# A four-layer convolution chain on one core: the second group's last layer norm by pairs, its input on 64x64 tiles, group statistics by one matmul, the last reciprocals on ACT

## The diff under test

- The eight attention images: the hand-written lists of PE, DVE and ACT get another order. `prepare()` moves behind group_stats(0), exps(6) before queries1(0), exps(7) and exps(9) before values1(0) and values1(1), and more of the kind.
- Group statistics: one matmul gives the averages twice (four columns); DVE subtracts the channel's own mean and minus epsilon from the first two of them and keeps the others. mv is ten columns wide; POOL clears it and puts minus epsilon into it, in place of epsgn. The table pairdiff goes from pack p1.
- Hex attention: `weights(gr)` is split. DVE keeps the sum (`exp_totals`) and the multiplication; the reciprocal is exp(-ln(sum)) on ACT (`inverse_totals`). cast(0) goes before head_sums(3), and parts of the products move around. One more keep_busy.
- The tail: the input of the second layer norm (centre_normed, feed_forward2) is written as four 64x64 and, for each h, four 128x64 matmuls of 256 columns, in the layout of D_IN (now D_HALF), so that the odd pairs' images come back to their own halves; the host no longer swaps them. The second norm of group 1 is taken pair by pair (n = 3 and 4, 256 columns each): feed_forward2 of group 1 does pair 0 first, then pair 1. Two chunks of conv2 and the first of conv3 use other banks. layer_norm(1) moves before relu_ff(0, 1) on DVE, relu_ff(0, 0) before log_variance(1) on ACT, norm_weights before squares(0).

The diff, its core; the hand-written lists are set to the left, and declarations and renamings are left out:

```diff
...
-D_IN = [psum[:, 4:6, 0:TOK], psum[:, 6:8, 0:TOK]]
-VARIANCE = [psum[:, 4:6, TOK:2 * TOK], psum[:, 6:8, TOK:2 * TOK], bank[6], bank[7]]
-D_OUT = bank[4:6]
+D_HALF = [psum[:, 4:6, 0:TOK], psum[:, 6:8, 0:TOK]]
+VARIANCE = [psum[:, 4:6, TOK:2 * TOK], psum[:, 6:8, TOK:2 * TOK]]
...
-RESULTS = [(bank[5], slice(0, 512))] + \
+RESULTS = [(bank[7], slice(0, 512))] + \
...
-CONV2_BANKS = [bank[4], bank[6], bank[0], bank[1]]
+CONV2_BANKS = [bank[4], bank[5], bank[0], bank[1]]
...
-def ln_input(n):
-    return D_IN[n] if n < GROUPS else D_OUT[n - GROUPS]
-def halves_like(ap, n):
-    return ap.rearrange("p (a b) -> p a b", b=TOK) if n < GROUPS else ap
+LN_STEPS = 2 * GROUPS + 1
+def ln_part(n):
+    return n % 2 if n < 3 else 1, slice(0, 2) if n < 3 else slice(n - 3, n - 2)
+def by_pair(ap):
+    return ap.rearrange("p (a b) -> p a b", b=TOK)
...
-    g.memset(epsgn[:, :], 0.0).then_inc(pool_step, 1)
+    g.memset(flat(mv[:, :, :]), 0.0).then_inc(pool_step, 1)
...
-    g.memset(epsgn[:, 1:2], EPS_GN).then_inc(eps_ready, 1)
+    g.memset(mv[:, :, 2:3], -EPS_GN).then_inc(eps_ready, 1)
...
+    def inverse_totals(gr):
+        act.wait_ge(hex_total, gr + 1)
+        s.activation(slog[:, gr, :], ssum[:, gr, :], ACT.Ln).then_inc(hex_log, 1)
+        act.wait_ge(hex_log, gr + 1)
+        s.activation(srec[:, gr, :], slog[:, gr, :], ACT.Exp, scale=-1.0).then_inc(hex_inverse, 1)
...
             act.wait_ge(d_ps, n - 1)
-            act.wait_ge(var_ps, n - 1)
-        s.activation(halves_like(sq[:, n % 2, :], n), ln_input(n), ACT.Square, bias=prep2t[:, 256 + n // 2:257 + n // 2])\
+            act.wait_ge(var_ps, min(n - 1, 2))
+        b, pairs = ln_part(n)
+        bias = 256 + (n >= GROUPS)
+        s.activation(by_pair(sq[:, b, :])[:, pairs, :], D_HALF[b][:, pairs, :], ACT.Square, bias=prep2t[:, bias:bias + 1])\
             .then_inc(sq_sb, 1)
...
         act.wait_ge(var_ps, n + 1)
-        s.activation(halves_like(lnv[:, n % 2, :], n), VARIANCE[n], ACT.Ln, bias=epsln[:, :]).then_inc(lnv_sb, 1)
+        b, pairs = ln_part(n)
+        s.activation(by_pair(lnv[:, b, :])[:, pairs, :], VARIANCE[b][:, pairs, :], ACT.Ln, bias=epsln[:, :])\
+            .then_inc(lnv_sb, 1)
...
         if n >= 2:
-            act.wait_ge(xhat_sb, n - 1)
-        s.activation(rstd[:, n % 2, :], lnv[:, n % 2, :], ACT.Exp, scale=-0.5).then_inc(rstd_sb, 1)
+            act.wait_ge(xhat_sb, min(n - 1, 2))
+        b, pairs = ln_part(n)
+        s.activation(by_pair(rstd[:, b, :])[:, pairs, :], by_pair(lnv[:, b, :])[:, pairs, :], ACT.Exp, scale=-0.5)\
+            .then_inc(rstd_sb, 1)
...
 act.wait_ge(consts, 1)
 queries0(0)
 exps(0)
+exps(1)
 queries0(1)
-exps(1)
+copy_probT(0)
 exps(2)
-copy_probT(0)
+copy_probT(1)
 exps(3)
-prepared_act()
-copy_probT(1)
 copy_probT(2)
 exps(4)
+exps(5)
 copy_probT(3)
-exps(5)
+prepared_act()
+exps(6)
 copy_probT(4)
 queries1(0)
 copy_probT(5)
 keys1(0)
+exps(7)
 values1(0)
-exps(6)
-exps(7)
+copy_probT(6)
+queries1(1)
 keys1(1)
-queries1(1)
-copy_probT(6)
 exps(8)
-values1(1)
 copy_probT(7)
 exps(9)
+values1(1)
 exps(10)
+copy_probT(8)
 queries1(2)
-copy_probT(8)
 keys1(2)
+copy_probT(9)
 values1(2)
-copy_probT(9)
 exps(11)
 copy_probT(10)
-exps(12)
 queries1(3)
 keys1(3)
+exps(12)
 copy_probT(11)
 values1(3)
 exps(13)
+exps(14)
 copy_probT(12)
-exps(14)
-exps(15)
 queries2(0)
 keys2(0)
 copy_probT(13)
+exps(15)
 values2(0)
 values2(1)
 queries2(1)
 keys2(1)
 copy_probT(14)
 queries2(2)
+values2(2)
+copy_probT(15)
 keys2(2)
-copy_probT(15)
 queries2(3)
-keys2(3)
-values2(2)
 hex_exps(0)
 values2(3)
+keys2(3)
+batch_norm_rows()
+inverse_totals(0)
 prepared2()
-batch_norm_rows()
 hex_exps(1)
+norm_weights()
+inverse_totals(1)
 squares(0)
-norm_weights()
 log_variance(0)
 inverse_std(0)
 squares(1)
+relu_ff(0, 0)
 log_variance(1)
-relu_ff(0, 0)
 inverse_std(1)
 relu_ff(0, 1)
+relu_ff(1, 0)
 squares(2)
+relu_ff(1, 1)
 log_variance(2)
-relu_ff(1, 0)
-relu_ff(1, 1)
 inverse_std(2)
 squares(3)
-conv1_out(0)
+squares(4)
 log_variance(3)
 inverse_std(3)
+conv1_out(0)
+log_variance(4)
+inverse_std(4)
 conv1_out(1)
 conv2_out(0)
 conv2_out(1)
...
         done(v.bn_stats(bnst[:, j, :], yT[:, j, :]))
-        v.bn_aggr(mv[:, j, :], bnst[:, j, :]).then_inc(stats_sb, 1)
+        dve.wait_ge(eps_ready, 1)
+        v.bn_aggr(mv[:, j, 0:2], bnst[:, j, :]).then_inc(stats_sb, 1)
...
         dve.wait_ge(gstats_ps, j + 1)
-        dve.wait_ge(eps_ready, 1)
-        n = 4 if j == 1 else 3
-        v.tensor_tensor(gmv[:, j, 0:n], O_BANK[:, 0:n], epsgn[:, 0:n], ALU.add).then_inc(gstats_sb, 1)
+        n = 5 if j == 1 else 4
+        v.tensor_tensor(gmv[:, j, 0:n], O_BANK[:, 0:n], mv[:, j, 0:2 * n:2], ALU.subtract).then_inc(gstats_sb, 1)
         dve.wait_ge(gstats_sb, j + 1)
-        v.scalar_tensor_tensor(out=gvar[:, j:j + 1], in0=gmv[:, j, 2:3], scalar=gmv[:, j, 2:3],
+        v.scalar_tensor_tensor(out=gvar[:, j:j + 1], in0=gmv[:, j, 0:1], scalar=gmv[:, j, 0:1],
                                in1=gmv[:, j, 1:2], op0=ALU.mult, op1=ALU.add).then_inc(gvar_ready, 1)
...
         dve.wait_ge(grs_ready, j + 1)
-        v.tensor_scalar(hT[:, j, :], yT[:, j, :], gmv[:, j, 0:1], grs[:, j:j + 1],
+        v.tensor_scalar(hT[:, j, :], yT[:, j, :], gmv[:, j, 2:3], grs[:, j:j + 1],
                         ALU.subtract, ALU.mult).then_inc(h_ready, 1)
...
+    def exp_totals(gr):
+        dve.wait_ge(hex_exp, gr + 1)
+        v.tensor_reduce(ssum[:, gr, :], sexp[:, gr, :, :].rearrange("p k n -> p n k"), AX.X, ALU.add)\
+            .then_inc(hex_total, 1)
     def weights(gr):
-        dve.wait_ge(hex_exp, gr + 1)
-        done(v.tensor_reduce(ssum[:, :], sexp[:, gr, :, :].rearrange("p k n -> p n k"), AX.X, ALU.add))
-        done(v.reciprocal(srec[:, gr, :], ssum[:, :]))
+        dve.wait_ge(hex_inverse, gr + 1)
         v.tensor_tensor(att[:, gr, :, :], sexp[:, gr, :, :], rep(srec[:, gr, :], NB), ALU.mult)\
...
         dve.wait_ge(rstd_sb, n + 1)
-        v.scalar_tensor_tensor(out=halves_like(xhat[:, n, :], n), in0=ln_input(n),
-                               scalar=prep2t[:, 256 + n // 2:257 + n // 2],
-                               in1=halves_like(rstd[:, n % 2, :], n), op0=ALU.add, op1=ALU.mult).then_inc(xhat_sb, 1)
+        b, pairs = ln_part(n)
+        bias = 256 + (n >= GROUPS)
+        v.scalar_tensor_tensor(out=by_pair(xhat[:, min(n, 3), :])[:, pairs, :], in0=D_HALF[b][:, pairs, :],
+                               scalar=prep2t[:, bias:bias + 1],
+                               in1=by_pair(rstd[:, b, :])[:, pairs, :], op0=ALU.add, op1=ALU.mult).then_inc(xhat_sb, 1)
...
 maxes(2)
 normalise(0)
 keys0(1)
-maxes(3)
 normalise(1)
 values0(0)
+maxes(3)
 normalise(2)
-normalise(3)
 maxes(4)
 maxes(5)
-values0(1)
+normalise(3)
 residual(0)
 stats(0)
+maxes(6)
 normalise(4)
 group_variance(0)
+values0(1)
 normalise(5)
 group_norm(0)
 residual(1)
 stats(1)
-maxes(6)
+maxes(7)
 group_variance(1)
-maxes(7)
+normalise(6)
 group_norm(1)
+normalise(7)
 residual(2)
-normalise(6)
 stats(2)
 maxes(8)
-normalise(7)
 maxes(9)
 group_variance(2)
 normalise(8)
+maxes(10)
 group_norm(2)
-maxes(10)
+normalise(9)
 residual(3)
 stats(3)
-normalise(9)
+maxes(11)
+group_variance(3)
 normalise(10)
-group_variance(3)
-maxes(11)
 group_norm(3)
+normalise(11)
 maxes(12)
-normalise(11)
-normalise(12)
 residual(4)
 maxes(13)
+normalise(12)
 maxes(14)
 maxes(15)
 normalise(13)
 residual(5)
 normalise(14)
+key_products(0, (0, 1, 2))
+residual(6)
 normalise(15)
-key_products(0, (0, 1))
-residual(6)
-key_products(0, (2,))
 key_products(1, (0, 1, 2))
-key_products(2, (0, 1))
+key_products(2, (0,))
 residual(7)
+key_products(2, (1,))
+shifted_scores(0)
 key_products(2, (2,))
-shifted_scores(0)
-key_products(3, (0, 1, 2))
+exp_totals(0)
+key_products(3, (0,))
 weights(0)
+key_products(3, (1, 2))
+weighted_values(0, 0)
 shifted_scores(1)
-weighted_values(0, 0)
-weighted_values(0, 1)
+weighted_values(0, 1, (0, 1))
+exp_totals(1)
+weighted_values(0, 1, (2,))
 weighted_values(1, 0, (0, 1))
 weights(1)
 weighted_values(1, 0, (2,))
...
 weighted_values(3, 1)
 layer_norm(0)
 relu_ff(0, 0)
+layer_norm(1)
 relu_ff(0, 1)
 conv_weights()
-layer_norm(1)
 relu_ff(1, 0)
 relu_ff(1, 1)
 layer_norm(2)
 conv1_out(0)
 layer_norm(3)
+layer_norm(4)
 conv1_out(1)
 conv2_out(0)
 conv2_out(1)
...
-            mm(O_BANK[:, 3:4], wvo1[:, 0:128], col("L1_conv_gn_bias"), start=True, stop=True)
-        mm(O_BANK[:, 0:2], table["pairavg"], mv[:, j, :], start=True, stop=True)
-        mm(O_BANK[:, 2:3], table["pairdiff"], mv[:, j, 0:1], start=True, stop=True)\
+            mm(O_BANK[:, 4:5], wvo1[:, 0:128], col("L1_conv_gn_bias"), start=True, stop=True)
+        mm(O_BANK[:, 0:4].rearrange("p (a b) -> p a b", b=2), table["pairavg"], rep(mv[:, j, 0:2], 2),
+           start=True, stop=True)\
...
-        if n < GROUPS:
-            for i in range(2):
-                ins = mm(VARIANCE[n][:, i, :], table["mean64"], sq[:, n, TOK * i:TOK * i + TOK],
-                         start=True, stop=True)
-        else:
```

(66 more changed lines are left out.)

## The computation

```python
# L0: attention over the 256 tokens of an image, no scaling
q = relu(x @ wq + bq); k = relu(x @ wk + bk); v = x @ wv + bv      # q, k have 8 channels
y = softmax(q k^T) v + x
# L1: group norm (32 groups of 2 channels over an image), attention with 64 channels
h = group_norm(y); z = softmax(q1 k1^T / 8) v1 @ Wo + bo + y
# L2: hexagonal attention (8 heads of 8, 7 neighbours), layer norm, feed forward, layer norm
a = attention(q, k[7 neighbours], v[7 neighbours]) @ out_w + out_b
s = layernorm(z + a); x2 = layernorm(s + relu(s @ w1^T + b1) @ w2^T + b2)
# L3: 1x1 conv to 128 channels, batch norm, relu, grouped 3x3 conv (32 groups of 4),
#     batch norm, relu, 1x1 conv back to 64 channels, residual, relu
```

## Baseline

| what | us |
|---|---|
| median of 3 runs | 106.84 |
| lowest, highest | 106.37, 108.24 |
| the profiled execution, its time | 106.36 |
| its span, first to last instruction | 104.5 |
| PE, DVE, ACT, POOL busy in it | 92.9, 68.5, 54.9, 26.5 |

### Profiler output for the unedited kernel

One profiled execution on the slowest core, in us unless ns is written; L12 is line 12 of the kernel. 1 busy time (PEld: TensorE's weight loads), 2 busy tenths in 40 slices (PEclk: granted clock), 3 DMA queues, 4 the chain that ended last, 5 costly groups with the idle time before them and its releaser, 6 DMA issues.

```text
span 104.5 us, 2331 instructions
## 1 busy us (share of the span) xinstructions
PE 92.9 (89%) x884; PEld 49.4 (47%) x884; DVE 68.5 (66%) x165; ACT 54.9 (53%) x146; POOL 26.5 (25%) x50
## 2 busy tenths in 40 slices
PE   6959999999899989899996849898999998999950
PEld 3536776466647565352733414353323221577420
DVE  2019998988889679999999999944444422201270
ACT  1316969299999999881732000362925372201260
POOL 7969100440203800000000828860000202000000
PEclk9999999999999999999999999999999999999999
DMA  2993000000000000000000000000000000000005
GB/s 66 259 373 155 0 0 0 6 0 3 3 0 0 6 0 0 0 0 6 0 0 0 0 0 6 0 0 0 0 0 0 3 6 3 0 6 6 0 0 201
DMA packets 1595, 2.90 MB, mean 28 GB/s; under 512 B 176, under 2 KB 1200, under 8 KB 1584
## 3 DMA queue, kind: packets, MB, share of 16 engines
q1 hardware_dynamic: 1152, 2.09, 5.9%
q10 hardware_dynamic: 432, 0.67, 1.9%
HBM read 2.23 MB, written 0.52 MB: 26 GB/s over the span
## 4 chain that ended last, share of the span: by engine, by line
PE 58%; ACT 15%; DVE 12%; POOL 6%; issue 5%; ACTq 0%; POOLq 0%; DVEq 0%
PE psum L1215 10%; ACT prob L444 6%; PE psum L951 6%; PE psum L940 5%; PE psum L1179 4%; PE psum L1099 4%; PE psum L1194 4%; PE psum L971 3%; PE psum L1135 3%; DVE qkprod L749 2%; POOL pads L353 2%; PE psum L1161 2%; PE psum L1208 2%; DVE ffh L265 2%; PE psum L1165 2%
## 5 line engine op out<-in xcount | busy, mean ns | idle before, releaser
L444 ACT ACTIVATE prob<-psum,nmax 128x256 f32<-128x256 f32 x32 | 14.9, 481 | 2.1 <-DVE nmax L677 1.9
L677 DVE TENSOR_REDUCE nmax<-psum 128x2 f32<-128x512 f32 x16 | 10.6, 681 | 2.4 <-PE psum L940 2.4
L1215 PE MATMUL psum<-pads,ctaps 32*32 32x512 f32 x288 | 12.0, 595 | 0.0
L451 ACT ACTIVATE probT<-psum 128x512 f32<-128x512 f32 x16 | 9.7, 604 | 1.8 <-PE psum L951 1.4
L951 PE MATMUL psum<-pv,probn 128*128 128x128 f32 x64 | 10.4, 285 | 0.1
L686 DVE TENSOR_SCALAR probn<-prob,rrec 128x256 f32<-128x256 f32 x32 | 10.0, 355 | 0.6
L522 ACT ACTIVATE sq<-psum,prep2t 128x512 f32<-128x512 f32 x4 | 2.7, 687 | 13.4 <-PE psum L1136 10.1
L940 PE MATMUL psum<-k,q 32*128 32x256 f32 (+1 forms) x64 | 8.1, 400 | 1.5 <-ACT q L437 1.1
L1215 PEld LDWEIGHTS psum<-pads,ctaps 32*32 32x32 f32 x288 | 6.6, 103 | 5.1 <-issue 2.2
L951 PEld LDWEIGHTS psum<-pv,probn 128*128 128x128 f32 x64 | 6.9, 143 | 4.3 <-issue 3.4
L971 PE MATMUL psum<-probT,v 128*64 128x256 f32 x64 | 8.7, 392 | 0.1
(11 more groups left out here) (171 smaller groups left out, 194.0 us busy)
## 6 DMA issues: line engine op xcount, KB each, us to landing
p<-in_p SPq DMA_DIRECT2D x1, 1012.5 KB, 7.3
xT<-in_xT SPq DMA_DIRECT2D x4, 128.0 KB, 4.1
p<-in_p ACTq DMA_DIRECT2D x1, 448.0 KB, 5.4
out_dram<-xT SPq DMA_DIRECT2D x1, 256.0 KB, 2.1
out_dram<-xT SPq DMA_DIRECT2D x2, 128.0 KB, 2.0
pv<-in_pv ACTq DMA_DIRECT2D x1, 128.0 KB, 3.1
p<-in_p ACTq DMA_DIRECT2D x1, 74.5 KB, 3.0
```

Of the source, the lines that this page charges most:

```text
L444: s.activation(prob[:, n % 3, b, :], S_BANK[n % 4][:, b * TOK:(b + 1) * TOK], ACT.Exp, bias=nmax[:, n, b:b + 1], accum_out=rsum[:, n, b:b ...
L451: s.activation(flat(probT[:, n % 4, :, :]), T_BANK, ACT.Copy).then_inc(probT_sb, 1)
L677: v.tensor_reduce(nmax[:, n, :], S_BANK[n % 4].rearrange("p (b m) -> p b m", b=BLK), AX.X, ALU.max, negate=True).then_inc(max_ready, 1)
L1215: ins = mm(CONV2_BANKS[c][32 * q:32 * q + 32, :], ctaps[own, t, :], pads[own, c, :, ty:ty + SIDE, tx:tx + SIDE], start=t == 0, stop=t == T ...
```

## A guess before measuring

Hand-offs among PE, DVE and ACT were taken to bound the attention steps, DVE the hex attention, PE the tail. Gains of 0.9, 1.18 and 0.55 summed to 2.6 us, from median 106.84 to 104.2 us; range 102.9 to 106.4.

## On the chip

The runs of before that stand beside those of after have their median at 106.61.

A forecast was written before the change was run, and what follows sets the result against it.

The forecast's parts named there:

- The order, 0.9: Eight attention images: the new order of PE, DVE and ACT lists was to gain 0.9 us, bounds -0.95 to 1.34.
- the sign that I had set: ACT at 18 to 21 us: idle time under 0.8 us would show the new attention order working.
- The walk: Attention steps: queues of PE, DVE and ACT followed step by step; DVE's last instruction before key products 0.7 us ahead.
- Group statistics, 0 beside the walk: Attention's group statistics: one matmul of one column goes, four times; counted inside the walk, nothing added.
- The reciprocals, 1.18: Hex attention: two reciprocals leave DVE for ACT, 0.59 us each, 1.18 together, with DVE the bound there.
- The cover: Hex attention: DVE work hiding ACT's answer (0.65 us taken), about 0.9 us for the first group, 1.2 for the second.
- The tail, 0.55: From ff1(0, 0) to conv1(1): changed blocks and split norm remove PE's wait; conv1(1) 0.55 us earlier, bounds 0 to 1.0.
- The sum and its base: Whole kernel: 2.6 us gain, profiled time 106.36 to 103.7; against the median 106.84, 0.48 above, 104.2.
- C: Hex attention: reciprocals give nothing, ACT's answer late or a table load; gain 1.4 us, time 105.4; chance 0.10.
- A: Attention images: new order wins nothing, as PE, ACT or DVE waits in new places; gain 1.7, time 105.1; chance 0.17.
- B: Attention and tail: all ACT idle time gone, blocks without cost of a change; gain 3.5, time 103.3; chance 0.11.
- D: Attention pairs: values1 behind exps(7), exps(9) delays project1, up to 0.96 us for each of four pairs; 108.9; chance 0.08.

## Review

### Why the prediction was right, and where its sizes were off

**What bounds the kernel.** As read: DVE through the hex attention, PE through the tail. All of the 2.34 us won ahead of the tail are there at cast(2) and reach ff1(0, 0) unchanged. The fourth idle matmul was foreseen to end at 59.9 and centre_input(0) at 60.5, "just covered"; they ended at 59.70 and 60.29, level with DVE. More taken off DVE alone would not bring cast(2) earlier in this list.

**The order, 0.9.** The term is right in its sum, and its inside is not. Checkpoints, before, forecast, after: queries1(0) 20.76, 20.84, 21.08; exps(8) 26.92, 26.7, 27.05; the start of normalise(14)'s products 41.22, 40.5, 40.84. The timeline of DVE shows the new waits for exps that I had walked into:

```profile
24.22 0.17 DVE L703 RECIPROCAL rrec<-rsum 128x2 f32<-128x2 f32 x1 [0.59 <-ACT prob L447]
...
34.32 0.17 DVE L703 RECIPROCAL rrec<-rsum 128x2 f32<-128x2 f32 x1 [0.58 <-ACT prob L447]
...
40.84 0.62 DVE L707 TENSOR_SCALAR probn<-prob,rrec 128x256 f32<-128x256 f32 x2
```

These and a third, of 0.51 at 37.60, had been put at 0.65, 0.75 and 0.45. The third was not new: the kernel before waits 0.75 us at the same normalise(12), at 36.12. ACT's gap before queries1(0) shrank from 1.38 to 0.82 us (the sign that I had set was under 0.8), since project1(0) came 0.24 us later than walked:

```profile
21.08 0.47 ACT L467 ACTIVATE q<-psum,qb 128x256 f32<-128x256 f32 x1 [0.82 <-PE psum L1057]
```

So the pair loop won 0.38 us at normalise(14), not 0.7, and only about half of it is the order: with the old order and the new group statistics the same products start at 40.99 and, shifted, at 43.95 - 2.97 = 40.98. Group statistics gave 0.24 of the 0.38 (0.16 when undone in the new order), the order 0.15 to 0.22. The walk was the step that was mis-sized. Where DVE goes on to the key products of the third pair it is 0.58 (47.45 to 46.87): 0.24 of group statistics, 0.30 of the attention order, the rest of where the copies of q, k and v stand. What is left of the 2.34 after 1.4 for the stretches from sum to product is 0.94, so 0.94 - 0.38 = 0.56 came behind normalise(14), where I had put 0.2. The walk was 0.32 too large and what follows it 0.36 too small: that the term came out at 0.9 is luck.

**Group statistics, 0 beside the walk.** 0.25 measured. I had walked one matmul's saving as part of the order and had not priced it. Four matmuls stood on PE between DVE's stats and DVE's variance, and for the first two pairs DVE waited for them.

**The reciprocals, 1.18.** I took the reciprocal's own pitch (0.59), and the undone kernel gives it back as it is: 2 x 0.59 on DVE's timeline and 1.22 us between the lowest times. What the term left out is the sum ahead of it: 53.47 to 54.43 is 0.96 us where the next instruction reads the sum, and 50.66 to 51.51 is 0.85 where it does not. Against before each sum with its reciprocal takes 1.55 - 0.85 = 0.70 us less, 1.4 in all. But the 0.11 us in each is won by the product run between the sum and its reader and not by ACT: the kernel with the reciprocals back on DVE has it too (50.56 to 51.42, 0.86). The cover was right: 0.87 us of key products for the first group, 1.13 of weighted values for the second, over an answer of 0.66 both times (51.51 to 51.91 + 0.26 = 52.17; 58.20 to 58.86), for which I had taken 0.65. That the gain is the cover's is shown by the kernel that had none: no gain.

**The tail, 0.55.** 0.60. The blocks are as worked out: 0.59 for the centre (foreseen 0.59), 1.01 twice for feed_forward2 (1.04 each), 1.88 for the four together (1.9), 0.63 for a variance half. PE shows no wait before conv1(1), and conv1_out(0) holds the taps until 82.78, 0.73 us after conv1(0) ended at 82.05, as foreseen (0.8). Another 0.15 us behind conv1(1) was not. It goes with the wait before conv1(1): the kernels that wait there have 16.76, 16.71 and 16.73 us behind its start (before, the old tail, the whole norm), those that don't have 16.60 in the kernel after and in the one with feed_forward2 together. Of this, 0.07 is in conv1(1) itself, which shows 1.13 us behind a wait (87.74) and 1.06 behind other matmuls (84.80). The rest is no more than what spans given to 0.1 us leave uncertain.

**The sum and its base.** 0.94 + 1.4 + 0.60 + 0.15 = 3.09, where the forecast had 2.6: 0.5 of the 0.95 by which 104.2 missed 103.25. The other 0.45 is the base. I set the sum against a median that stood 0.48 above the profiled execution; the kernel after has its median 0.04 above its own.

**The rivals.** C (reciprocals worth nothing) fell by the kernel that undoes them. A (order worth nothing) fell by the checkpoints above and by the one fast execution with the old attention order; it was nearer than its chance says, since the order proper gave 0.35 to 0.4 of the 0.9. B (3.5 us) had the reciprocals at 1.18 and both others at their limits; the time came out nearest to it (103.3), but not its mechanism: ACT still has 24.0 - 22.04 = 1.96 us idle in 20 to 44, and the centre block did not come down to 0.43. D (the values1 loop) did not set the pace. PE's waits in the kernel after, 20 to 44 us (engine and line, what it waited for, us in total, times, longest):

```profile
PE psum L1055 <- issue: 0.4, 1, 0.4
PE psum L1055 <- DVE hT L737: 0.4, 1, 0.4
```

project1 (L1055) waited once for its input from DVE and once, for 0.4 us, for what the profile doesn't name, where v of the pair before comes into question: ACT's values1(0) ends at 24.09 + 0.38 = 24.47, and project1(1) starts at 24.56 after a wait of 0.44. So D's mechanism was most likely there, above the 0.4 us that I had set as a sign, but for one pair of four; D needed more than 0.43 us for each pair. values1 back ahead of exps(7) and exps(9) alone was not run.

### What to carry to other kernels

Price an operation that leaves a busy engine by its start-to-start time, and put other work in its place, or the round trip to the other engine eats the gain. Work between an instruction and the one that reads its result wins a little more (0.11 us here), whichever engine computes what stood between. A hand-written order is only as good as its fit to the neighbours' lists: the same step early on one engine and late on another cost 0.9 us here, more than the order itself gave. When two blocks are joined or a norm is split, look first for what stood between them as cover.

### What the runs showed of the hardware

What I had not expected:

- A DVE sum of 128x448 into 128x64 holds DVE for 0.85 us when other work follows it and 0.96 when the next instruction reads its result; the reciprocal of 128x64 costs 0.59 on top.
- Ln or Exp of 128x64 took 0.26 us on ACT, 0.28 from start to start, and the whole round trip from the end of the DVE sum to the next DVE product 0.59 us (53.50 + 0.85 to 54.94).
- One change of TensorE's block shape cost 0.14 us: two blocks of 128x64 tiles and 256 columns took 1.88 us in a row and 2 x 1.01 with a block of another shape between them.
- TensorE's clock fell in executions of kernels whose PE was busy too. The kernel with the old attention order is such a case: 103.57 us at a clock of 1.00, 104.86 and 104.89 at 0.98. One stretch of its profiled execution, in the columns of the earlier trace rows:

```profile
54.00:58.00 4.00, 4.00 (x20) 1.20 (x20) 2.66 (x6) 0.00 (x0) 1.13 (x2) 0.70 0.00 0
```

The clock was granted at 0.70 with PE busy throughout, and DVE, which waited for PE, fell from 3.93 us (the kernel after, in 54 to 58) to 2.66. The fall was at 53, and from 48 to 53 PE had been busy for 4.74 of 5 us; in the kernel after it was busy for 4.74 us there too, and the clock stayed at 1.00. Why an execution of the same kernel has it and the next has not stays open.
